# Layer 0 attention: probabilities turned by DMA transposes, value products a head at a time, sums on ScalarE, scaling on GpSimd

## The diff under test

A unit's scaled row tile is now turned by one DMA transpose that SyncE issues, SBUF to SBUF, into a buffer that holds a whole head (two such buffers); TensorE's transposes and ScalarE's copies of them are gone. The products with V are done once for a head, four products of 512 columns. The row sums are all made on ScalarE, by a copy that accumulates, in place of VectorE; the reciprocals are taken for two units at once; GpSimd does all the scalings. The factor D0^-0.5 is applied to Q when its bias is added, so the shift subtracts the maximum itself. The output projection is accumulated in a PSUM bank of its own, a part after every second head. An exponential waits for the transfer that last read its buffer, and the DMA transposes wait for the scaling.

```diff
--- before.py
+++ after.py
@@ -374,22 +374,15 @@
 
 
 
     NP = 4 * C0 // 2 + NT
     NU = NT * HEADS0
 
-    COPY, SHIFT, EXP, SUM, TURN, TURN_COPY, VALUE, HEAD_COPY = 1, 1, 2, 3, 5, 6, 8, 9
-    STEPS = NU + HEAD_COPY
-    SHIFTERS, SCALERS = ('dve',), ('dve', 'pool')
-    SCORES, EXPS, TURNED, STATS = 4, 8, 2, 6
-    COSTS = [1.6] * NP + [1.55] * NU + [1.0] * HEAD_COPY + [6.0]
+    COPY, EXP, SUM, SCALE, VALUE, HEAD_COPY, OUT = 1, 2, 3, 4, 8, 9, 10
+    STEPS = NU + OUT
+    SCORES, EXPS, TURNED, STATS = 4, 8, 2, 8
+    ACT_SUMS = (0, 1)
+    COSTS = [1.6] * NP + [1.55] * NU + [1.0] * OUT + [3.0]
 
     def __init__(self, k, s):
         self.k = k
@@ -399,59 +392,49 @@
         self.heads = self.q
         self.v = s.sb("att_v", [P, NT, HEADS0 * D0], BF16)
         self.sc, self.ex = s.sb("scores", [P, self.SCORES, T], BF16), s.sb("exps", [P, self.EXPS, T], BF16)
-        self.pt = s.sb("probsT", [P, self.TURNED, 2, NT, P], BF16)
-        self.junk = s.sb("junk", [P, T], BF16)
-        self.top, self.ntop = s.sb("top", [P, self.STATS], BF16), s.sb("ntop", [P, self.STATS])
-        self.tot, self.inv = s.sb("tot", [P, self.STATS], BF16), s.sb("inv", [P, self.STATS])
+        self.pt = s.sb("probsT", [P, self.TURNED, NT, T], BF16)
+        self.junk, self.junk_act = s.sb("junk", [P, T], BF16), s.sb("junk_act", [P, T], BF16)
+        self.top, self.tot = (s.sb(n, [P, self.STATS], BF16) for n in ("top", "tot"))
+        self.inv = s.sb("inv", [P, self.STATS])
         self.s_ps = [s.psum(f"att_s{i}", [P, T]) for i in range(2)]
-        self.o_ps, self.pt_ps = s.psum("att_o", [P, T]), s.psum("att_pt", [P, 2, NT, P], BF16)
+        self.o_ps, self.y_ps = s.psum("att_o", [P, T]), s.psum("att_y", [P, T])
         (self.bias_ready, self.proj_ready, self.proj_copied, self.rotated, self.qk_ready, self.v_ready,
-         self.s_ready, self.s_copied, self.top_ready, self.e_ready, self.summed, self.inv_ready, self.pt_ready,
-         self.pt_copied, self.o_ready, self.o_copied, self.y_ready, self.dve_done) = (
+         self.s_ready, self.s_copied, self.shifted, self.e_ready, self.summed_act, self.summed_dve, self.inv_ready,
+         self.scaled, self.o_ready, self.o_copied, self.y_ready, self.dve_done) = (
              s.sem(f"att_{n}") for n in (
              "bias_ready", "proj_ready", "proj_copied", "rotated", "qk_ready", "v_ready", "s_ready", "s_copied",
-             "top_ready", "e_ready", "summed", "inv_ready", "pt_ready", "pt_copied", "o_ready", "o_copied", "y_ready",
+             "shifted", "e_ready", "summed_act", "summed_dve", "inv_ready", "scaled", "o_ready", "o_copied", "y_ready",
              "dve_done"))
-        self.shifted = {e: s.sem(f"att_shifted_{e}") for e in sorted(set(self.SHIFTERS))}
-        self.scaled = {e: s.sem(f"att_scaled_{e}") for e in sorted(set(self.SCALERS))}
-    @staticmethod
-    def turn_of(engines, u):
-        name = engines[u % len(engines)]
-        return name, sum(engines[x % len(engines)] == name for x in range(u + 1))
-    def wait_shifted(self, eng, u):
-        name, n = self.turn_of(self.SHIFTERS, u)
-        eng.wait_ge(self.shifted[name], n)
-    def wait_scaled(self, eng, u):
-        name, n = self.turn_of(self.SCALERS, u)
-        eng.wait_ge(self.scaled[name], n)
-    def shift(self, eng, name, u):
-        if 0 <= u < self.NU and self.turn_of(self.SHIFTERS, u)[0] == name:
-            row, ntop = self.sc[:, u % self.SCORES, :], self.ntop[:, u % self.STATS:u % self.STATS + 1]
-            eng.wait_ge(self.top_ready, u + 1)
-            if name == "act":
-                ins = eng.activation(row, row, ACT.Identity, scale=D0 ** -0.5, bias=ntop)
-            else:
-                ins = eng.tensor_scalar(row, row, D0 ** -0.5, ntop, ALU.mult, ALU.add)
-            ins.then_inc(self.shifted[name], 1)
-    def scale(self, eng, name, u):
-        if 0 <= u < self.NU and self.turn_of(self.SCALERS, u)[0] == name:
-            row, inv = self.ex[:, u % self.EXPS, :], self.inv[:, u % self.STATS:u % self.STATS + 1]
-            eng.wait_ge(self.inv_ready, u + 1)
-            eng.tensor_scalar(row, row, inv, 1.0, ALU.mult, ALU.mult).then_inc(self.scaled[name], 1)
+        self.turned = [s.sem(f"att_turned{i}") for i in range(self.EXPS)]
+    def wait_summed(self, eng, u):
+        n = sum(x % 2 in self.ACT_SUMS for x in range(u + 1))
+        if n:
+            eng.wait_ge(self.summed_act, n)
+        if u + 1 - n:
+            eng.wait_ge(self.summed_dve, u + 1 - n)
+    def wait_turned(self, eng, u):
+        eng.wait_ge(self.turned[u % self.EXPS], 16 * (u // self.EXPS + 1))
+    def stat(self, stat, u, n=1):
+        at = u % self.STATS
+        return stat[:, at:at + n]
+    def sync(self, sp):
+        for u in range(self.NU):
+            h, t = divmod(u, NT)
+            sp.wait_ge(self.scaled, u + 1)
+            if t == 0 and h >= self.TURNED:
+                sp.wait_ge(self.o_ready, h - self.TURNED + 1)
+            sp.dma_start_transpose(self.pt[:, h % self.TURNED, :, t * P:(t + 1) * P],
+                                   self.ex[:, u % self.EXPS, :]).then_inc(self.turned[u % self.EXPS], 16)
 
     def tensor(self, pe):
 
         wb, xn = self.k.w, self.k.xnb
         n = 0
@@ -475,29 +458,22 @@
                 product(xn[:, t * P:(t + 1) * P], wb("wv")[:, h * T:(h + 1) * T])
             yield
         for i in range(self.STEPS):
-            u = i - self.TURN
-            if 0 <= u < self.NU and u % 2:
-                pair = u // 2
-                if pair:
-                    pe.wait_ge(self.pt_copied, pair)
-                for x in (u - 1, u):
-                    self.wait_scaled(pe, x)
-                    for c in range(NT):
-                        ins = pe.transpose(self.pt_ps[:, x % 2, c, :], self.ex[:, x % self.EXPS, c * P:(c + 1) * P],
-                                           wb("identb"))
-                ins.then_inc(self.pt_ready, 1)
+            u = i - self.OUT
+            if u >= 0 and u % (2 * NT) == 2 * NT - 1:
+                self.output(pe, u // (2 * NT))
             u = i - self.VALUE
-            if 0 <= u < self.NU:
-                h, t = divmod(u, NT)
+            if 0 <= u < self.NU and u % NT == NT - 1:
+                h = u // NT
                 lo = D0 * (h % 2)
-                pe.wait_ge(self.pt_copied, u // 2 + 1)
-                if u == 0:
+                for t in range(NT):
+                    self.wait_turned(pe, NT * h + t)
+                if h == 0:
                     pe.wait_ge(self.v_ready, NT)
-                if u % (2 * NT) == 0 and u:
-                    pe.wait_ge(self.o_copied, u // (2 * NT))
+                if h % 2 == 0 and h:
+                    pe.wait_ge(self.o_copied, h // 2)
                 for c in range(NT):
-                    ins = pe.matmul(self.o_ps[lo:lo + D0, t * P:(t + 1) * P], self.v[:, c, h * D0:(h + 1) * D0],
-                                    self.pt[:, u // 2 % self.TURNED, u % 2, c, :], start=(c == 0), stop=(c == NT - 1))
+                    ins = pe.matmul(self.o_ps[lo:lo + D0, :], self.v[:, c, h * D0:(h + 1) * D0],
+                                    self.pt[:, h % self.TURNED, c, :], start=(c == 0), stop=(c == NT - 1))
                 ins.then_inc(self.o_ready, 1)
             if i < self.NU:
                 h, t = divmod(i, NT)
@@ -510,17 +486,15 @@
                 pe.matmul(self.s_ps[i % 2][:, :], self.q[lo:lo + D0, h // 2, t * P:(t + 1) * P],
                           self.kk[lo:lo + D0, h // 2, :], start=True, stop=True).then_inc(self.s_ready, 1)
             yield
-        pe.wait_ge(self.o_copied, C0)
-        for c in range(C0):
-            ins = pe.matmul(self.s_ps[0][:, :], wb("wo")[:, c * P:(c + 1) * P], self.heads[:, c, :],
-                            start=(c == 0), stop=(c == C0 - 1))
-        ins.then_inc(self.y_ready, 1)
-        yield
+        yield
+    def output(self, pe, c):
+        pe.wait_ge(self.o_copied, c + 1)
+        pe.matmul(self.y_ps[:, :], self.k.w("wo")[:, c * P:(c + 1) * P], self.heads[:, c, :],
+                  start=(c == 0), stop=(c == C0 - 1)).then_inc(self.y_ready, 1)
 
     def scalar(self, act):
 
         for m in range(self.NP):
             for i in range(2):
@@ -535,21 +509,23 @@
                 act.activation(dst, self.s_ps[n % 2][:, :], ACT.Copy).then_inc(self.proj_copied, 1)
             yield
         for i in range(self.STEPS):
-            u = i - self.TURN_COPY
-            if 0 <= u < self.NU and u % 2:
-                pair = u // 2
-                act.wait_ge(self.pt_ready, pair + 1)
-                if pair >= self.TURNED:
-                    act.wait_ge(self.o_ready, 2 * (pair - self.TURNED + 1))
-                act.activation(self.pt[:, pair % self.TURNED, :, :, :], self.pt_ps[:, :, :, :],
-                               ACT.Copy).then_inc(self.pt_copied, 1)
-            self.shift(act, "act", i - self.SHIFT)
             u = i - self.EXP
             if 0 <= u < self.NU:
```

(91 more changed lines are left out.)

## The computation

```python
def _L0_attn_ref(input_embeds, Wq, bq, Wk, bk, Wv, bv, Wo, bo):   # 16 heads of 64, S = 512
    ...
    q, k, v = (split_heads(q), split_heads(k), split_heads(v))
    q, k = _apply_rope(q, k)
    scale = 1.0 / math.sqrt(HEAD_SIZE)
    scores = jnp.einsum('bhqd,bhkd->bhqk', q, k) * scale
    attn = jax.nn.softmax(scores, axis=-1)
    out = jnp.einsum('bhqk,bhkd->bhqd', attn, v)
    out = out.transpose(0, 2, 1, 3).reshape(B, S, NUM_HEADS * HEAD_SIZE)
    return out @ Wo.T + bo
...
x = L0_attn_input_embeds
xn = _layernorm(x, axis=-1)
x = x + _L0_attn_ref(xn, ...) + _L0_ffn_ref(xn, ...)   # layer 0; _L0_ffn_ref is two local-attention layers
# layers 1, 2 and 3 follow
```

## The kernel as it stood

| what | value |
|---|---|
| median of 3 runs | 724.51 us (724.51 to 746.54) |
| the profiled execution's own time | 725.96 us |
| its span on the slowest core | 724.2 us |
| spans of all cores | 718.4 to 724.2 us |
| granted TensorE clock, mean of each core | 0.830 to 0.845 |
| busy over the span: PE, DVE, ACT, POOL | 606.4, 556.2, 334.1, 258.8 us |
| first and last exponential of this attention | 89.1 and 292.1 us |

### Its profile

How to read it: one execution, slowest core, us unless ns; L and a number is a source line. 1 busy time by engine, 2 the same in 40 slices (tenths; PEclk the granted TensorE clock), 3 DMA queues, 4 the chain that set the end, 5 groups by cost and what they waited for, 6 DMA issues and landing times. The chain is left out here.

```text
span 724.2 us, 7898 instructions; the slowest of 8 cores (718.4 to 724.2 us)
## 1 busy us (share of the span) xinstructions
PE 606.4 (84%) x2209; PEld 301.7 (42%) x2209; DVE 556.2 (77%) x1250; ACT 334.1 (46%) x616; POOL 258.8 (36%) x234
## 2 busy tenths in 40 slices
PE   4877979889997989978999998994878477977986
PEld 2434445535555554544444444332463133332332
DVE  3898799877879998455868552877735889999996
ACT  1437768452356785413231222652315767734540
POOL 0470432114742331100000000330011198998995
PEclk9997799776876777677999997997757769987887
DMA  8930000000000000050121000000040213352320
GB/s 242 351 128 0 1 2 1 0 1 1 0 2 1 1 1 1 1 160 3 44 88 54 33 1 0 1 0 1 0 117 0 62 44 85 95 127 57 61 58 14
DMA packets 8459, 33.31 MB, mean 46 GB/s; under 512 B 960, under 2 KB 1216, under 8 KB 7776
## 3 DMA queue, kind: packets, MB, share of 16 engines
q1 hardware_dynamic: 8416, 32.81, 16.4%
HBM read 32.48 MB, written 0.33 MB: 45 GB/s over the span
## 5 line engine op out<-in xcount | busy, mean ns | idle before, releaser
L2174 DVE TENSOR_TENSOR_SCAN s_ss_st<-s_ss_da,s_banks 128x512 f32<-128x512 f32 x64 | 74.6, 1207 | 1.1
L879 POOL TENSOR_TENSOR s_loc_work<-s_loc_work,s_loc_tot 128x384 f32<-128x384 f32 x32 | 27.9, 872 | 66.9 <-DVE s_loc_tot L1013 66.9
L448 POOL TENSOR_SCALAR s_exps<-s_exps,s_inv 128x512 bf16<-128x512 bf16 x32 | 22.7, 711 | 79.0 <-DVE s_inv L635 79.0
L552 ACT ACTIVATE s_exps<-s_scores 128x512 bf16<-128x512 bf16 x64 | 39.8, 627 | 15.2 <-DVE s_scores L440 15.1
L618 DVE TENSOR_SCALAR_CACHE_REDUCE s_scores<-s_att_s 128x512 bf16<-128x512 f32 x64 | 43.5, 680 | 0.7 <-PE s_att_s L510 0.3
L624 DVE TENSOR_SCALAR_CACHE_REDUCE s_junk<-s_exps 128x512 bf16<-128x512 bf16 x64 | 43.6, 681 | 0.0
L2210 POOL TENSOR_TENSOR s_ss_hc<-s_ss_st,s_ss_cs 128x512 f32<-128x512 f32 x32 | 40.9, 1278 | 7.1 <-DVE s_ss_st L2174 7.0
L2311 PE MATMUL s_banks<-s_hid,s_experts 128*128 128x512 f32 x64 | 35.2, 678 | 8.7 <-DVE s_norm_cen L2373 8.7
L1412 DVE TENSOR_TENSOR s_hid<-s_gate,s_u_ps 128x512 f32<-128x512 f32 x32 | 22.0, 686 | 25.2 <-PE s_u_ps L1331 21.8
L2024 PE MATMUL s_banks<-s_ss_hc,held_pack 128*128 128x512 f32 x64 | 37.6, 672 | 2.7 <-DVE s_ss_hc L2184 1.7
L2215 POOL TENSOR_TENSOR s_ss_hc<-s_ss_st,s_ss_cs 128x512 f32<-128x512 f32 x31 | 39.6, 1278 | 0.0
(11 more groups left out here) (461 smaller groups left out, 1494.5 us busy)
## 6 DMA issues: line engine op xcount, KB each, us to landing
s_ss_cs<-held_c SPq DMA_DIRECT2D x32, 256.0 KB, 4.2
s_experts<-in_moe SPq DMA_DIRECT2D x8, 768.0 KB, 5.1
held_pack<-in_pack SPq DMA_DIRECT2D x1, 4947.5 KB, 40.8
s_experts<-in_moe SPq DMA_DIRECT2D x8, 512.0 KB, 6.6
held_pack_early<-in_pack_early SPq DMA_DIRECT2D x1, 3050.0 KB, 26.4
held_pack_early<-in_pack_early SPq DMA_DIRECT2D x1, 1357.0 KB, 9.7
held_packb<-in_packb SPq DMA_DIRECT2D x1, 1320.2 KB, 14.2
held_pack_early<-in_pack_early SPq DMA_DIRECT2D x1, 1024.0 KB, 17.0
```

What stands on the lines that cost most here:

```text
L552: act.activation(self.ex[:, u % self.EXPS, :], self.sc[:, u % self.SCORES, :], ACT.Exp).then_inc(self.e_ready, 1)
L2174: dve.tensor_tensor_scan(self.st[:, r, c, way], self.da[:, u % self.DEEP, c, way], self.dbu[:, c, way], 0.0, ALU.mult, ALU.add).then_inc(s ...
```

## Measured

Faster: a run takes 2.7% less time than it did.

The changed kernel took 705.16 us (median of 4 runs, 703.31 to 710.94) against 724.79 us: ratio 0.9727, 95% interval 0.9685 to 0.9768, so faster. The profiled execution took 703.31 us, with a span of 701.5 us on its slowest core, core 2.

What follows compares the result with a forecast made beforehand. Layer 0 was taken as bound by TensorE and VectorE side by side. TensorE's 27 us, matched by VectorE, plus 1 or 2 for the projection, less 2 for waits, gave 724.5 - 27 = 697 us, 8 in 10 between 676 and 730.

Steps and rivals of the forecast that it cites:

- TensorE's part lies on the path: Layer 0: dropping 256 turning products and swapping narrow value products for wide ones leaves TensorE about 27 us less, all gained.
- the price of the score products: Layer 0, TensorE: 64 wide value products of 512 columns should cost about what score products do, 28.6 us.
- VectorE's part: Layer 0: VectorE loses 64 sums, half its scalings and half its reciprocals, about 50 us; as much as TensorE's 27 counts.
- The term for that wait: Layer 0: 2 us charged against the gain for new waits of reciprocals on ScalarE.
- about 1.4 us a softmax step: Dense run of softmax steps in layer 0: ScalarE, given the sums, becomes the slowest engine at this pace.
- The transposing transfer: Layer 0 rival: 64 transfers at 4.2 us, one at a time, take 269 us; about 788 us whole; slower over 2%: 0.16.
- the sum: Whole kernel: layer 0 ends about 27 us sooner, 724.5 - 27 = 697 us.

## Looking back

### Why the prediction of 697 us was near for a partly wrong reason

The main cause of the measured 19.6 us (724.79 to 705.16 us) is that the 64 row sums moved from VectorE to ScalarE: with them put back on VectorE and TensorE's old amount of work in both kernels, layer 0 took 17.4 us more. The move pays only together with the rest of the change; in the kernel before, alone, it cost 13 us. Some cores spend over 100 us of layer 0 at a granted TensorE clock of 0.81 of full speed (point 5). On cores with at most about 15 us of it, layer 0 took:

| kernel | layer 0, us, median |
|---|---|
| before | 301.8 |
| turning by DMA and scaling on GpSimd; sums on VectorE, TensorE's old amount of work | 297.4 |
| the same with the sums on ScalarE | 280.0 |
| the whole change (second profile) | 283.9 |
| before, with only the sums moved to ScalarE | 314.8 |

The first and the last two rows are from one chip, the second and third from another. With the sums back on VectorE and TensorE's work left short, layer 0 took 301.7 us, on the chip of the second and third rows.

1. **"TensorE's part lies on the path": this step failed.** The prediction took 27 us from TensorE's lost products. With 256 turning products, the narrow value products and the late projection put back into the changed kernel, layer 0 took 280.0 us (on another chip) instead of 283 to 284 us, not 310. With the sums on VectorE, on one chip, the same work back gave 297.4 us instead of 301.7 us. The products put back waited for nothing, so what the old order of turning, copying and multiplying cost by its waits is not in this test; with both loads back that order is still absent, and layer 0 took 297.4 us against 301.8 us before (on another chip), so its absence, GpSimd's scaling and the fewer reciprocals come to about 4 us together. The wide products were taken at the price of the score products, 28.6 us; they were busy 20.8 us. A busy share of 80% and more on TensorE was no sign that its work set the pace. Busy time is no measure of work here, as it grows when the clock is lower: the changed kernel's TensorE was busy 226.59 us in 284 at a mean clock of 0.87, and with all the old work back 229.87 us in 278 at 0.92.

2. **VectorE's part was on the path, but ScalarE took back half of it.** The prediction took about 50 us off VectorE and charged 2 us for reciprocals that wait for ScalarE. With the sums put back on VectorE beside TensorE's old work, layer 0 rose from 280.0 to 297.4 us; VectorE's busy time differed by 247.00 - 207.59 = 39.4 us, and its wait for the sums was 18.1 us (20.6 us in the changed kernel). The 50 us itself was well sized: from before to after VectorE's busy time in layer 0 fell from 255.7 to 207.7 us. The term for that wait was mis-sized by a factor of ten.

3. **ScalarE was rightly put at about 1.4 us a softmax step, and what the sums are worth depends on the kernel around them.** An exponential, a sum and the reading of its accumulator took 622 + 618 + 193 ns. With the sums moved alone, in the old kernel, ScalarE was busy 203.75 us in 313, VectorE waited 48.7 us for it, and the kernel became slower, ratio 1.0138. In the changed kernel ScalarE has 32.5 us of copies less and 52 us of sums more, and VectorE waits 20.6 us. Whether that room on ScalarE makes the difference is not shown: the changed kernel also waits for the sums once for two units instead of for each, and behind the shift instead of ahead of it, and within those 48.7 us ScalarE spent only 10.0 us on copies.

4. **The transposing transfer did not set the pace.** It was feared at 4.2 us each in single file, 269 us in all against softmax steps that were put at 205 us (203 us by the first and last exponential of the profile before); it landed in 2.5 us (2.4 to 4.2), issuing it took 1.19 us, within the step time, and on the core looked at whatever needed it started at least 0.2 us after it had landed.

5. **The clock was not in the prediction and moved about 7 us out of layer 0 and 8 us into layer 1.** In the first profile of before every core ran 116 to 137 us of layer 0 at a granted clock of 0.81. In a second profile of the same kernel two cores had that stretch and took 308.5 and 309.2 us, and the six without it took 301.8 us. So about 7 of the 25 us by which layer 0 shortened in the first two profiles go with the clock and not with the work. In the profile after, the stretch lay in layer 1 (28 to 66 us), which took 134.8 us instead of 126.7. The two about cancel: 25.5 - 8.1 us, and 3 us from layer 3, make 20.4 us, near the measured 19.6; at like clocks layer 0 differs by 301.8 - 283.9 = 17.9 us, on one chip. The chip matters: the kernel before had a mean clock of 0.86 or less in 52 of 56 readings (seven executions, eight cores each) on one chip and in 2 of 56 on another. The kernel matters too, perhaps: on the first of these two chips the changed kernel with all of TensorE's old work had so low a clock in 7 of 32 readings, so TensorE's larger work alone does not bring it on every time.

So the sum came out 7 to 9 us too large, and the direction held. That it was so near is in part luck: the 27 us were TensorE's, which were worth nothing, and the gain was VectorE's, whose 50 us shrank by its new waits.

### What to carry to other kernels

When several engines are each 80% busy in a shared stage, put one engine's removed work back and look, before counting its busy time as gain; here TensorE's 27 us were worth nothing and VectorE's 39 us were worth 17. Before handing work to an engine, add up what it holds in the dense stretch, and count who will wait for the result, how often and ahead of what: the same move of the row sums gave 17 us in the changed kernel and cost 13 us in the kernel before, where ScalarE still had its copies and VectorE waited for every single sum, ahead of work that ScalarE needed. And compare stages core by core at like granted clocks, since a stretch at 0.81 lengthened a stage by 7 to 19 us.

### What the runs showed of the hardware

**Less work on TensorE, and a lower clock.** With TensorE's old work in the changed kernel the clock was at 0.50 (1.2 GHz) for 32 to 43 us of layer 0; without it, for 58 to 72 us in the first profile after. With the sums on VectorE the same pair gave 50 to 57 and 71 to 89 us. Layer 0 was about 4 us longer with the lighter TensorE each time: 283.9 against 280.0 us on two chips, 301.7 against 297.4 us on one. That the lower clock is the reason for these 4 us is likely and not shown. One such place, core 0, in the changed kernel and then with TensorE's work back:

```profile
200.00:206.00 6.00, 2.78 (x15) 1.39 (x15) 4.91 (x18) 3.84 (x12) 2.05 (x3) 0.78 0.22 44
206.00:222.00 16.00, 15.44 (x61) 7.86 (x59) 12.36 (x39) 11.30 (x38) 7.12 (x10) 0.50 0.22 42
```

```profile
200.00:206.00 6.00, 4.39 (x44) 3.18 (x44) 5.75 (x18) 5.30 (x19) 2.86 (x4) 0.95 0.23 46
206.00:222.00 16.00, 15.48 (x106) 9.19 (x105) 12.82 (x41) 13.37 (x41) 7.72 (x11) 0.80 0.18 34
```

TensorE was busy 2.78 of 6 us and then ran 16 us at 0.50, busy all the while; with the extra products it was busy 4.39 of 6 us, and the next 16 us held 0.80 and 106 instructions instead of 61. The two runs are not at the same place of the program to the microsecond, and were on two chips, so this shows the pattern and not a price.

**What the 0.81 stretch costs differs by stage.** In layer 1, where TensorE is busy 116 of 126 us, 116 and 117 us at 0.81 made 143.9 us of 124.8 (19 us; two cores against five others of one execution of the kernel with the sums alone moved). In layer 0, 131 to 135 us of it made 309 us of 301.8 (7 us), and in the kernel with the sums off VectorE and a tile of zeros turned, 127 to 148 us made 290.0 of 277.9 (12 us).
